# Routed experts in pairs of 64-row halves, one half in each 64 columns of the array

## The chip, the cores and the metric

One core of a Trainium2 chip runs the whole program; nothing is shared between cores. The time is device microseconds of one execution. The kernel before took a median of 813.33 us in 3 runs (813.2 to 814.99).

## What is computed

A transformer layer on 1024 tokens (8 batches of 128) of width 512, all in float32: `x = x + attention(layernorm(x), ctx)`, then `x = x + ffn(layernorm(x))`. The attention (32 heads, 8 key/value heads, rotary embedding) isn't touched. The feed-forward part is a mixture of 16 experts, of which each token uses 2, and a shared one:

```python
scores = softmax(xt @ router_w + router_b) + router_bias
# the 2 best of the 4 groups of experts, the 2 best experts in them: idx, gate
h = silu(xt @ w1 + b1) * (xt @ w2 + b2)      # for each expert: 512 -> 128
y = y + ge[:, None] * (h @ w3 + b3)          # 128 -> 512, with the token's gate
z = silu(xt @ sw1 + sb1) * (xt @ sw2 + sb2) @ sw3 + sb3
```

## The kernel before, in words

The program is written by hand for each engine, with semaphores between them (`pe`, `act`, `pool`, `dve`, `sp` in the code). The order on each engine is the order of its function. An AP is a view of a buffer; `bank[0..7]` are the eight PSUM banks of 128 partitions x 512 float32.

**Ahead of the routed part.** Attention runs until about 640 us, then come layer norm, router, the shared expert and the sorting of tokens by expert. Each token has two (token, expert) entries, 2048 in all. DVE counts the entries of each expert, rounds each count up to whole blocks of 128 rows (L1501, L1503: comparison with `tile_starts` and a sum), sums them up to first rows (`first_e`), gives every entry a slot, and splits it into `block_of` and `in_block` (L1512 to L1519). The number of blocks is fixed at its worst case, `NB = (2048 - 16) // 128 + 16 = 31`, whatever the routing is; blocks that no expert needs are computed as well. From one-hots of block and place (`block_hot`, L1516, 16 x 31 columns; `token_of`, whose parts ACT and POOL make, L1049, L1052, L1232; `place_hot`, L1521) 16 bf16 matmuls (L797) find which token stands in each row of each block: `token_i` for the gathers, `row_i` for the scatters. `expert_i` (L1535 to L1541) is each block's expert, read into a register by PE's `value_load` at L855; `expert_hot` is the one-hot of it that adds the biases. The weights of all 16 experts are kept in SBUF (`res`, 16 x (1024 + 512) columns); SP loads the last three experts from 674.8 us on (L518, L520).

**The routed loop** runs over the 31 blocks, in software-pipelined order. On PE, iteration i does:

1. `routed_turn(i+1)`: four 128x128 transposes of the next block's gathered rows (L811).
2. `routed_turn_h(i-1)`: one transpose of the previous block's h (L836).
3. `routed_inner(i)`: four float32 matmuls, stationary the turned rows (128x128), moving the expert's w1 and w2 (256 columns), L826; then one float32r matmul for the biases, L828. A float32 matmul appears in the trace as two records, each with a weight load.
4. `routed_out(i-1)`: one float32 matmul, stationary the turned h, moving w3 (512 columns), L845.

ACT copies turned rows to SBUF (`routed_copy(i+1)`, L1063) and computes silu (L1072). DVE copies the turned h (L1563), multiplies silu with the second half (L1576), and copies the product to SBUF (L1570). POOL issues one indirect gather (L1240, into 4 buffers) and one indirect scatter (L1249) in each iteration. Behind the loop, the rows are read back from DRAM (L554, L1079), scaled by gates and added (L1588, L1268), and stored (L561).

PSUM: the turned rows have banks 0 and 1, inner products 2 and 3, turned h 4 and 5, outputs 6 and 7; each alternates with i.

Of the kernel before, what the change touches and what calls it, by code (L numbers as in the profile page):

```python
# [21 lines left out]
AX_X = mybir.AxisListType.X  # L22
# [21 lines left out]
TOP = 2  # L44
NB = (TOP * T - NE) // P + NE
CONSTS = 15
BLOCKS_MAX = 32
RG = 4
# [75 lines left out]
def build(nc, x, ctx_in, pos, mask, wq, wkv, wo, rw, rb, rbias, w12, w3, b3, rope, iota, ident_in, out):  # L124
# [4 lines left out]
    with ExitStack() as stack:  # L129
        def sem(name):  # L130
            return stack.enter_context(nc.semaphore(f"s_{name}"))
# [69 lines left out]
        routed_h = at(37 * KB, "routed_h", [P, 2, P])  # L201
        routed_ht = at(38 * KB, "routed_ht", [P, 2, P])

        gates_t = [at((48 + 2 * h) * KB, f"gates_t{h}", [BLOCKS, HALF], F32R) for h in range(2)]
# [26 lines left out]
        sums_e = later("sums_e", [P, NE, NE])  # L231
        over_e = r3[:, :, :].rearrange("p b e -> p (b e)").rearrange("p (e b) -> p e b", b=B)
        blocks_e = later("blocks_e", [P, NE])
# [3 lines left out]
        earlier = later("earlier", [P, RG, RG])  # L237
        tile_starts = later("tile_starts", [P, B])
        block_starts = later("block_starts", [P, BLOCKS_MAX])
        block_no = later("block_no", [P, BLOCKS_MAX])  # L240
        tile_no = later("tile_no", [P, TOP, B])
# [4 lines left out]
        rank_gate = later("rank_gate", [P, TOP * B])  # L246
        expert_f = later("expert_f", [P, BLOCKS_MAX])
        expert_i = later("expert_i", [P, BLOCKS_MAX], I32)
        token_p = later("token_p", [P, BLOCKS_MAX])
# [3 lines left out]
        token_i = later("token_i", [P, BLOCKS_MAX], I32)  # L253
        expert_hot = later("expert_hot", [P, BLOCKS_MAX], F32R)
        b12 = later("b12", [P, 2 * P], F32R)
# [141 lines left out]
        b12_split = sem("b12_split")  # L397
        x_gathered = [sem(f"x_gathered{i}") for i in range(XBUF)]
        rt_turned = sem("rt_turned")
        rt_copied = sem("rt_copied")  # L400
# [164 lines left out]
        def _(pe):  # L565
# [234 lines left out]
            for b in range(TPH):  # L800
                shared_out(b)

            def routed_turn(i):

                pe.wait_ge(x_gathered[i % XBUF], 16 * (i // XBUF + 1))
                if i < 2:
                    pe.wait_ge(h_done, 3)
                else:
                    pe.wait_ge(rt_copied, i - 1)
                for c in range(C):  # L810
                    ins = pe.transpose(bank[i % 2][:, tile_cols(c)], gather_x[:, i % XBUF, tile_cols(c)], ident[:, :])  # L811
                ins.then_inc(rt_turned, 1)

            def routed_inner(i, e):

# [7 lines left out]
                dst = bank[2 + i % 2][:, 0:2 * P]  # L823
                w = res[:, bass.ds(e, 1), 0:2 * C * P].rearrange("p o (a c n) -> p (o a) c n", a=2, c=C)
                for c in range(C):
                    pe.matmul(dst.rearrange("p (a n) -> p a n", a=2), turned_x[:, i % 2, c, :], w[:, :, c, :],  # L826
                              start=c == 0, stop=False)
                pe.matmul(dst, expert_hot[:, i:i + 1].to_broadcast([P, P]), b12[:, :], start=False,  # L828
                          stop=True).then_inc(rt_inner, 1)

# [23 lines left out]
            for i in range(NB):  # L854
                e = pe.value_load(expert_i[0:1, i:i + 1], min_val=0, max_val=NE - 1)  # L855
# [12 lines left out]
        def _(act):  # L868
# [189 lines left out]
            def routed_copy(i):  # L1058
# [30 lines left out]
        def _(pool):  # L1089
# [114 lines left out]
            nc.gpsimd.tensor_scalar(earlier_e[:, :, :], earlier_e[:, :, :], 0.0, None, ALU.is_gt).then_inc(order_ready, 1)  # L1204
            ramp(tile_starts[:, :], [[P, B]]).then_inc(order_ready, 1)
            ramp(block_starts[:, :], [[P, BLOCKS_MAX]]).then_inc(order_ready, 1)
            ramp(block_no[:, :], [[1, BLOCKS_MAX]]).then_inc(order_ready, 1)
            ramp(tile_no[:, :, :], [[0, TOP], [1, B]]).then_inc(order_ready, 1)
# [63 lines left out]
        def _(dve):  # L1272
# [210 lines left out]
            for k in range(TOP):  # L1483
# [6 lines left out]
                if k == 0:  # L1490
# [16 lines left out]
            link(nc.vector.scalar_tensor_tensor(out=r2[:, :, :], in0=first_e[:, :].unsqueeze(1).to_broadcast([P, B, NE]),  # L1507
                                                scalar=float(P), in1=counts[:, 0:B, :], op0=ALU.mult, op1=ALU.add))
            own = sums_e[:, :, :].rearrange("p (k b) e -> p k b e", k=TOP)
# [6 lines left out]
            nc.vector.tensor_tensor(block_hot[:, :, 0:NB], block_of[:, :].unsqueeze(2).to_broadcast([P, TOP * B, NB]),  # L1516
                                    block_no[:, 0:NB].unsqueeze(1).to_broadcast([P, TOP * B, NB]),
                                    ALU.is_equal).then_inc(block_hot_ready, 1)
# [4 lines left out]
            for h in range(2):  # L1523
# [11 lines left out]
            link(nc.vector.tensor_tensor(end_e[:, :], first_e[:, :], blocks_e[:, :], ALU.add))  # L1535
            ended = block_hot[:, :, :].rearrange("p n i -> p (n i)")[:, 0:NB * NE].rearrange("p (i e) -> p i e", e=NE)
            link(nc.vector.tensor_tensor(ended, end_e[:, :].unsqueeze(1).to_broadcast([P, NB, NE]),
                                         block_no[:, 0:NB].unsqueeze(2).to_broadcast([P, NB, NE]), ALU.is_le))
            link(nc.vector.reduce_sum(expert_f[:, 0:NB], ended, AX_X))
            link(nc.vector.tensor_scalar(expert_f[:, 0:NB], expert_f[:, 0:NB], float(NE - 1), None, ALU.min))  # L1540
            link(nc.vector.tensor_copy(expert_i[:, 0:NB], expert_f[:, 0:NB]))  # L1541
            nc.vector.tensor_scalar(expert_hot[:, 0:NB], expert_f[:, 0:NB], own_row[:, :], None,
                                    ALU.is_equal).then_inc(experts_ready, 1)
# [21 lines left out]
            def routed_y_copy(i):  # L1565
# [4 lines left out]
                nc.vector.tensor_copy(routed_y[:, i % YBUF, :], bank[6 + i % 2][:, :]).then_inc(rt_y_copied, 1)  # L1570

            for i in range(NB):
# [83 lines left out]
```

## Time and profile before

| | |
|---|---|
| median of 3 runs | 813.33 us |
| the profiled execution, its time | 814.11 us |
| its span (first to last instruction) | 812.3 us |
| PE busy, share of the span | 92% |
| ACT, DVE, POOL busy | 37%, 73%, 38% |
| granted PE clock, mean of the span | 0.981 of full |
| routed loop, inner product 0 to the last one | 686.8 to 783.8 us |
| behind it, to the end | 28.5 us |

Durations come from that one execution. PE is the matmul stream, PEld the weight loads beside it; a matmul's duration is longer than its step, since matmuls are pipelined and their ends are modelled. "<-" names what ended an engine's idle time. The chain is the work that ended last, followed back from the end; each row of it is a step that the next one waited for.

### The profile page before, as it was taken

To read this page: it belongs to the slowest core of one execution; us is meant where nothing else is said; L and a number is where in the kernel's file an instruction comes from. 1 tells how busy PE (TensorE), PEld (TensorE's weight loads), DVE (VectorE), ACT (ScalarE), POOL (GpSimd) and SP (SyncE) were. 2 spreads that over 40 slices of the span, in tenths; PEclk is the share of its full clock that TensorE was granted. 3 is DMA by queue.
4 is the path that set the end of the run, shared out by engine and by line. 5 is a ranking of instruction groups with operands and counts; after the bars stand their busy time and mean duration, and the time that the engine had idled before them with its cause. 6 is when DMAs were issued, how large, how long until landed. Compare 5 with 4: busy or idle time off the path is not lost.

```text
span 812.3 us, 11239 instructions
## 1 busy us (share of the span) xinstructions
PE 748.7 (92%) x3771; PEld 619.2 (76%) x3771; DVE 592.5 (73%) x1003; ACT 299.7 (37%) x869; POOL 312.1 (38%) x298
## 2 busy tenths in 40 slices
PE   2989999999999999999999999999998979999980
PEld 2867887888788878878887887888776757777750
DVE  6789887886888698778869877886888586333335
ACT  2634434441543334244424434442444341222211
POOL 3573234331623343253315235322422413565532
PEclk9999999999999999999999999999999999999995
DMA  9120021002102010210101021002048405454528
GB/s 352 52 91 40 1 78 52 2 0 78 52 0 77 0 52 0 77 52 0 38 40 52 0 77 52 0 0 42 1 165 314 171 4 194 143 158 163 166 95 313
DMA packets 22723, 65.90 MB, mean 81 GB/s; under 512 B 5491, under 2 KB 5619, under 8 KB 20262
## 3 DMA queue, kind: packets, MB, share of 16 engines
q1 hardware_dynamic: 16582, 47.17, 15.9%
q0 software_dynamic: 4960, 16.26, 6.3%
q10 hardware_dynamic: 1152, 2.10, 0.7%
q8 instruction: 17, 0.28, 0.2%
q14 instruction: 12, 0.10, 0.0%
HBM read 53.19 MB, written 12.32 MB: 81 GB/s over the span
## 4 chain that ended last, share of the span: by engine, by line
PE 70%; DVE 19%; ACT 3%; issue 3%; POOL 2%; DMA 2%; ACTq 0%; DVEq 0%; POOLq 0%
PE bank_ps L568 16%; PE bank_ps L570 16%; PE bank_ps L569 16%; PE bank_ps L826 7%; PE bank_ps L672 4%; PE bank_ps L845 3%; PE bank_ps L680 3%; ACT sb_probs L963 2%; DVE sb_probs L1349 2%; DVE sb_rope_b L1320 2%; DVE sb_rope_b L1319 2%; DVE sb_capped L1328 2%; PE bank_ps L811 2%; DVE sb_rope_a L1318 2%; DVE sb_neg_max L1333 1%
## 5 line engine op out<-in xcount | busy, mean ns | idle before, releaser
L963 ACT ACTIVATE sb_probs<-sb_capped,sb_neg_max 128x128 f32<-128x128 f32 x256 | 99.8, 391 | 93.9 <-DVE sb_neg_max L1333 93.9
L1124 POOL TENSOR_TENSOR sb_q_t<-sb_rope_a,sb_rope_b 128x512 f32<-128x512 f32 x64 | 82.7, 1292 | 114.2 <-DVE sb_rope_b L1320 114.2
L568 PE MATMUL bank_ps<-sb_act_hi,sb_wq_lo 128*128 128x512 f32 x256 | 103.6, 405 | 0.1
L568 PE MATMUL bank_ps<-sb_wo_hi,sb_o_lo 128*128 128x512 f32 x256 | 101.6, 397 | 2.3 <-DVE sb_o_lo L1361 2.2
L570 PE MATMUL bank_ps<-sb_act_hi,sb_wq_hi 128*128 128x512 f32 x256 | 100.3, 392 | 0.0
L570 PE MATMUL bank_ps<-sb_wo_hi,sb_o_hi 128*128 128x512 f32 x256 | 99.8, 390 | 0.0
L569 PE MATMUL bank_ps<-sb_act_lo,sb_wq_hi 128*128 128x512 f32 x256 | 99.8, 390 | 0.0
L569 PE MATMUL bank_ps<-sb_wo_lo,sb_o_hi 128*128 128x512 f32 x256 | 99.7, 390 | 0.0
L1091 POOL TENSOR_TENSOR sb_wq_lo<-sb_wq_raw,sb_wq_hi 128x512 fp32r<-128x512 f32 x32 | 41.3, 1292 | 102.7 <-ACT sb_wq_hi L894 102.7
L971 ACT CAST sb_o_hi<-bank_ps 128x512 fp32r<-128x512 f32 x64 | 37.6, 588 | 116.5 <-PE bank_ps L570 116.4
L956 ACT CAST sb_probs_hi<-bank_ps 128x512 fp32r<-128x512 f32 x64 | 37.6, 587 | 98.3 <-PE bank_ps L680 98.3
L672 PEld LDWEIGHTS bank_ps<-sb_k_t,sb_q_t 128*128 128x128 f32 x512 | 67.2, 193 | 4.4
L1349 DVE TENSOR_TENSOR sb_probs<-sb_probs,sb_row_inv 128x512 f32<-128x512 f32 x64 | 67.7, 1057 | 2.2
L1091 POOL TENSOR_TENSOR sb_wo_lo<-sb_wo_raw,sb_wo_hi 128x512 fp32r<-128x512 f32 x32 | 41.8, 1335 | 70.3 <-ACT sb_wo_hi L902 70.3
L672 PE MATMUL bank_ps<-sb_k_t,sb_q_t 128*128 128x128 f32 x512 | 68.2, 277 | 0.0
L826 PE MATMUL bank_ps<-sb_res,sb_turned_x 128*128 x248 | 58.9, 380 | 0.0
L1318 DVE TENSOR_TENSOR sb_rope_a<-bank_ps,sb_cos_t 128x512 f32<-128x512 f32 x80 | 54.8, 685 | 4.5 <-POOL sb_q_t L1124 2.8
L568 PEld LDWEIGHTS bank_ps<-sb_wo_hi,sb_o_lo 128*128 128x128 f32 x256 | 48.1, 188 | 12.8 <-DVE sb_o_lo L1361 3.2
L1357 DVE TENSOR_TENSOR sb_acc<-sb_acc,bank_ps 128x512 f32<-128x512 f32 x64 | 43.9, 685 | 19.0 <-PE bank_ps L570 17.9
L570 PEld LDWEIGHTS bank_ps<-sb_act_hi,sb_wq_hi 128*128 128x128 f32 x256 | 48.0, 188 | 10.8
L1320 DVE TENSOR_TENSOR sb_rope_b<-bank_ps,sb_sin_t 64x512 f32<-64x512 f32 x80 | 55.4, 693 | 1.1
L570 PEld LDWEIGHTS bank_ps<-sb_wo_hi,sb_o_hi 128*128 128x128 f32 x256 | 48.1, 188 | 10.3
(235 smaller groups left out, 1591.6 us busy)
## 6 DMA issues: line engine op xcount, KB each, us to landing
sb_wq_raw<-wq SPq DMA_DIRECT2D x8, 1024.0 KB, 4.8
sb_wo_raw<-wo SPq DMA_DIRECT2D x8, 1024.0 KB, 4.8
sb_res<-w SPq DMA_DIRECT2D x16, 512.0 KB, 6.5
sb_wkv_raw<-wkv SPq DMA_DIRECT2D x8, 512.0 KB, 5.5
sb_res<-w SPq DMA_DIRECT2D x16, 256.0 KB, 7.1
sb_acc<-x SPq DMA_DIRECT2D x2, 1024.0 KB, 9.2
rows_scratch<-sb_q_t SPq DMA_DIRECT2D x8, 256.0 KB, 4.3
sb_gather_y<-y_scratch SPq DMA_DIRECT2D x8, 256.0 KB, 6.5
```

Source lines behind the costliest of these rows:

```text
L568: pe.matmul(out_ap, st_lo, mv_hi, start=first, stop=False)
L569: pe.matmul(out_ap, st_hi, mv_lo, start=False, stop=False)
L570: return pe.matmul(out_ap, st_hi, mv_hi, start=False, stop=last)
L672: ins = pe.matmul(bank[2 + s % 2][:, tile_cols(j)], q_t[:, j, tile_cols(s)], k_t[:, tile_cols(s)], start=True, stop=True)
L826: pe.matmul(dst.rearrange("p (a n) -> p a n", a=2), turned_x[:, i % 2, c, :], w[:, :, c, :], start=c == 0, stop=False)
L963: ins = nc.scalar.activation(probs[:, s % 2, j, :], capped[:, s % 2, j, :], ACT.Exp, bias=neg_max[:, s % 2, j:j + 1], scale=1.0, accum_out ...
L1091: return nc.gpsimd.tensor_tensor(dst, raw, hi.bitcast(F32), ALU.subtract)
L1124: nc.gpsimd.tensor_tensor(dst, rope_a[:, part, :], rope_b[:, part, :], ALU.add).then_inc(roped, 1)
L1318: nc.vector.tensor_tensor(rope_a[:, r, :], src[:, :], cos_t[:, half(h)], ALU.mult)
L1320: nc.vector.tensor_tensor(rope_b[0:D2, r, :], src[D2:P, :], sin_t[D2:P, half(h)], ALU.mult).then_inc(proj_read, 1)
L1349: nc.vector.tensor_tensor(probs[:, s % 2, :, :], probs[:, s % 2, :, :], row_inv[:, s % 2, :].unsqueeze(2).to_broadcast([P, J, P]), ALU.mul ...
L1357: nc.vector.tensor_tensor(acc[:, b, :], acc[:, b, :], bank[6 + b % 2][:, :], ALU.add).then_inc(out_added, 1)
```

## The change

`ROWS = 64`, `PARTS = 2`: an expert's rows are rounded up to 64, which makes at most `(2048 - 16) // 64 + 16 = 47` halves, in 24 pairs (`NB`), `NQ = 48` halves. A pair is still 128 rows; its two halves may belong to different experts. Half 0 takes its weights from `res`, at the register offset of its expert. For half 1, ACT copies its expert's w1 and w2 (1024 columns) to `part_w`, and DVE its w3 (512 columns) to `part_w3`, both with two buffers. The four inner matmuls become eight, each with 64 stationary columns, the second half's written to PSUM partitions 64 to 127; the output matmul becomes four, by column half and row half. Biases are added by one matmul of the full array as before, with a stationary operand `row_hot` that DVE spreads from two columns of `expert_hot`. Transposes stay.

```diff
+PARTS = 2
+ROWS = P // PARTS
+NB = -(-((TOP * T - NE) // ROWS + NE) // PARTS)
+NQ = NB * PARTS
+COPY_ACT = (1,)
+COPY_DVE = ()
+CONSTS = 13
+BLOCKS_MAX = NB
...
             def routed_inner(i, e):
...
+                pe.wait_ge(w_copied_act, len(COPY_ACT) * (i + 1))
+                if COPY_DVE:
+                    pe.wait_ge(w_copied_dve, len(COPY_DVE) * (i + 1))
+                own = res[:, bass.ds(e, 1), 0:2 * C * P].rearrange("p o (a c n) -> p (o a) c n", a=2, c=C)
                 for c in range(C):
-                    pe.matmul(dst.rearrange("p (a n) -> p a n", a=2), turned_x[:, i % 2, c, :], w[:, :, c, :],
-                              start=c == 0, stop=False)
-                pe.matmul(dst, expert_hot[:, i:i + 1].to_broadcast([P, P]), b12[:, :], start=False,
-                          stop=True).then_inc(rt_inner, 1)
+                    for x in range(PARTS):
+                        w = own if x == 0 else part_w[i % 2][x]
+                        pe.matmul(bank[2 + i % 2][part(x), 0:2 * P].rearrange("p (a n) -> p a n", a=2),
+                                  turned_x[:, i % 2, c, part(x)], w[:, :, c, :], start=c == 0, stop=False)
+                pe.wait_ge(rows_hot, i + 1)
+                pe.matmul(bank[2 + i % 2][:, 0:2 * P], row_hot[:, i % 2, :], b12[:, :], start=False, stop=True).then_inc(rt_inner, 1)
...
             def routed_out(i, e):
...
-                pe.matmul(bank[6 + i % 2][:, :], routed_ht[:, i % 2, :],
-                          res[:, bass.ds(e, 1), 2 * C * P:2 * C * P + E].rearrange("p o n -> p (o n)"),
-                          start=True, stop=True).then_inc(rt_out, 1)
+                pe.wait_ge(w3_copied, i + 1)
+                own = res[:, bass.ds(e, 1), 2 * C * P:RES].rearrange("p o n -> p (o n)")
+                for n in range(2):
+                    cols = slice(n * E // 2, (n + 1) * E // 2)
+                    for x in range(PARTS):
+                        w3_part = own if x == 0 else part_w3[i % 2][x]
+                        ins = pe.matmul(bank[6 + i % 2][part(x), cols], routed_ht[:, i % 2, part(x)], w3_part[:, cols],
+                                        start=True, stop=True)
+                ins.then_inc(rt_out, 1)
...
+            def routed_weights(i):
+
+                if i == 0:
+                    act.wait_ge(experts_ready, 1)
+                    act.wait_ge(res_loaded, NE * 32)
+                    act.wait_ge(h2_ready, 4)
+                    act.wait_ge(tokens_found, 1)
+                if i == 1:
+                    act.wait_ge(y_ready, B)
+                if i >= 2:
+                    act.wait_ge(rt_inner, i - 1)
+                for x in COPY_ACT:
+                    n = i * PARTS + x
+                    e = act.value_load(expert_i[0:1, n:n + 1], min_val=0, max_val=NE - 1)
+                    nc.scalar.copy(part_w[i % 2][x][:, :, :, :].rearrange("p a c n -> p (a c n)"),
+                                   res[:, bass.ds(e, 1), 0:2 * C * P].rearrange("p o n -> p (o n)")).then_inc(w_copied_act, 1)
+
+            routed_weights(0)
             routed_copy(0)
             for i in range(NB):
                 if i + 1 < NB:
                     routed_copy(i + 1)
+                    routed_weights(i + 1)
                 act.wait_ge(rt_inner, i + 1)
...
-            link(nc.vector.tensor_tensor(over_e[:, :, :], counts[:, B, :].unsqueeze(2).to_broadcast([P, NE, B]),
-                                         tile_starts[:, :].unsqueeze(1).to_broadcast([P, NE, B]), ALU.is_gt))
-            link(nc.vector.reduce_sum(blocks_e[:, :], over_e[:, :, :], AX_X))
+            link(nc.vector.tensor_scalar(blocks_e[:, :], counts[:, B, :], 0.5 * (ROWS - 1), 1.0 / ROWS, ALU.add, ALU.mult))
+            link(nc.vector.tensor_scalar(blocks_e[:, :], blocks_e[:, :], ROUND, None, ALU.add))
+            link(nc.vector.tensor_scalar(blocks_e[:, :], blocks_e[:, :], ROUND, None, ALU.subtract))
...
+            def routed_w3(i):
...
+                for x in range(1, PARTS):
+                    n = i * PARTS + x
+                    e = dve.value_load(expert_i[0:1, n:n + 1], min_val=0, max_val=NE - 1)
+                    ins = nc.vector.tensor_copy(part_w3[i % 2][x][:, :], res[:, bass.ds(e, 1), 2 * C * P:RES].rearrange("p o n -> p (o n)"))
+                ins.then_inc(w3_copied, 1)
+
+            def spread_hot(i):
...
+                nc.vector.tensor_copy(row_hot[:, i % 2, :].rearrange("p (x n) -> p x n", x=PARTS),
+                                    expert_hot[:, i * PARTS:(i + 1) * PARTS].unsqueeze(2).to_broadcast([P, PARTS, ROWS])
+                                    ).then_inc(rows_hot, 1)
+
+            dve.wait_ge(experts_ready, 1)
+            routed_weights(0)
+            spread_hot(0)
             for i in range(NB):
+                if i + 1 < NB:
+                    spread_hot(i + 1)
                 if i > 0:
                     routed_ht_copy(i - 1)
+                if i + 1 < NB:
+                    routed_weights(i + 1)
+                routed_w3(i)
```

With `COPY_DVE` empty, DVE's `routed_weights` returns at once. The experts' numbers and one-hots are made for 48 halves (`ended`, 48 x 16 columns), the tokens' one-hots for 24 pairs.

## Rows read from the trace of the kernel before

**Rows 1.** The page: busy engines, and the chain that ended last by engine

```profile
PE 748.7 (92%) x3771; PEld 619.2 (76%) x3771; DVE 592.5 (73%) x1003; ACT 299.7 (37%) x869; POOL 312.1 (38%) x298
...
PE 70%; DVE 19%; ACT 3%; issue 3%; POOL 2%; DMA 2%; ACTq 0%; DVEq 0%; POOLq 0%
```

**Rows 2.** Windows: length, PE, PEld, DVE, ACT, POOL busy, PEclk, DMA share, GB/s

```profile
0.00:640.00 640.00, 606.87 (x3078) 511.46 (x3079) 509.80 (x816) 255.49 (x778) 239.19 (x227) 1.00 0.17 60
...
686.80:783.80 97.00, 96.67 (x477) 74.69 (x475) 35.16 (x91) 25.91 (x60) 52.99 (x54) 1.00 0.46 147
783.80:812.30 28.50, 4.25 (x15) 2.37 (x14) 13.93 (x18) 2.95 (x5) 8.79 (x7) 0.64 0.69 249
```

**Rows 3.** The chain, one block of the routed loop: start us, us, what

```profile
703.06 1.73 PE bank_ps L826 x8
704.79 0.12 PE bank_ps L828
704.90 0.86 PE bank_ps L845 x2
705.76 0.44 PE bank_ps L811 x4
706.20 0.11 PE bank_ps L836
```

**Rows 4.** Windows (columns of rows 2), ten blocks; groups of the loop, busy and mean

```profile
732.50:765.00 32.50, 32.50 (x162) 25.16 (x161) 11.80 (x31) 8.64 (x21) 19.58 (x21) 1.00 0.52 160
...
L1063 ACT COPY sb_turned_x<-bank_ps 128x512 f32<-128x512 f32 x27 | 15.8, 586 | 27.5 <-PE bank_ps L811 27.5
```

**Rows 5.** Timeline of PE and PEld; records of L826 (min/median/max ns); chain, last block

```profile
655.03 0.39 PE L568 MATMUL bank_ps<-sb_act_hi,sb_ew_lo 128*128 128x512 f32 x1
655.03 0.19 PEld L569 LDWEIGHTS bank_ps<-sb_act_lo,sb_ew_hi 128*128 128x128 f32 x1
...
L826 PE MATMUL bank_ps<-sb_res,sb_turned_x x248: 379/379/478, 686.8 to 785.4; 128*128 x124
...
783.93 1.86 PE bank_ps L826 x8
```

**Rows 6.** Timeline of PE where 16-column products follow 128-column ones

```profile
644.15 0.39 PE L570 MATMUL bank_ps<-sb_act_hi,sb_ew_hi 128*128 128x512 f32 x1
644.38 0.40 PE L568 MATMUL bank_ps<-sb_act_hi,sb_rw_lo 128*16 128x512 f32 x1
644.61 0.40 PE L569 MATMUL bank_ps<-sb_act_lo,sb_rw_hi 128*16 128x512 f32 x1
```

**Rows 7.** Single lines (min/median/max ns), landing of L520; chain at block 0

```profile
L894 ACT CAST sb_wq_hi<-sb_wq_raw x32: 614/623/626, 22.7 to 539.5; 128x512 fp32r<-128x512 f32 x32
...
L1291 DVE TENSOR_SCALAR sb_q_t<-sb_acc,sb_mean_var,sb_rstd x16: 515/546/1486, 13.7 to 640.5; 128x512 f32<-128x512 f32 x16
...
L855 PEldq TENSOR_LOAD <-sb_expert_i x31: 295/300/507, 682.3 to 781.6; - x31
...
L520 SPq DMA_DIRECT2D sb_res<-w x16: 432/450/741, 599.0 to 677.7; - x16
...
DMA to landing us min/median/max: 3.7/7.1/11.8
...
686.99 1.73 PE bank_ps L826 x8
```

**Rows 8.** Timeline of DVE, POOL and PE while slots and tokens are found

```profile
663.21 0.29 DVE L1501 TENSOR_TENSOR sb_r<-bank_ps,sb_tile_starts 128x128 f32<-128x128 f32 x1
...
666.01 0.17 DVE L1512 TENSOR_SCALAR sb_block_of<-sb_slots 128x16 f32<-128x16 f32 x1
...
666.64 0.68 DVE L1516 TENSOR_TENSOR sb_block_hot<-sb_block_of,sb_block_no 128x496 f32<-128x496 f32 x1
...
667.46 3.15 POOL L1232 TENSOR_TENSOR sb_token_of<-sb_block_hot,sb_tile_no 128x496 bf16<-128x496 f32 x1 [11.29 <-DVE sb_block_hot L1516]
...
670.71 0.84 PE L797 MATMUL bank_ps<-sb_token_of,sb_place_hot 128*128 128x93 bf16 x16 [2.78 <-POOL sb_token_of L1232]
```

More of the change, by code:

```diff
@@ L44 @@
 TOP = 2
-NB = (TOP * T - NE) // P + NE
-CONSTS = 15
-BLOCKS_MAX = 32
+PARTS = 2
[6 more added lines that the diff above has]
+BLOCKS_MAX = NB
 RG = 4
@@ L202, in build @@
         routed_ht = at(38 * KB, "routed_ht", [P, 2, P])
+        homes = ((39,), (52,))
+        part_w = [[None] + [at(first * KB, f"part_w{i}{x}", [P, 2, C, P]) for x, first in enumerate(homes[i], 1)] for i in range(2)]
+        part_w3 = [[None] + [at((first + 4) * KB, f"part_w3{i}{x}", [P, E]) for x, first in enumerate(homes[i], 1)] for i in range(2)]
+        ended = at(56 * KB, "ended", [P, NQ, NE])
+        row_hot = at(108 * KB, "row_hot", [P, 2, P], F32R)
         gates_t = [at((48 + 2 * h) * KB, f"gates_t{h}", [BLOCKS, HALF], F32R) for h in range(2)]
@@ L231, in build @@
         sums_e = later("sums_e", [P, NE, NE])
-        over_e = r3[:, :, :].rearrange("p b e -> p (b e)").rearrange("p (e b) -> p e b", b=B)
         blocks_e = later("blocks_e", [P, NE])
@@ L237, in build @@
         earlier = later("earlier", [P, RG, RG])
-        tile_starts = later("tile_starts", [P, B])
-        block_starts = later("block_starts", [P, BLOCKS_MAX])
-        block_no = later("block_no", [P, BLOCKS_MAX])
+        part_no = later("part_no", [P, NQ])
         tile_no = later("tile_no", [P, TOP, B])
@@ L246, in build @@
         rank_gate = later("rank_gate", [P, TOP * B])
-        expert_f = later("expert_f", [P, BLOCKS_MAX])
-        expert_i = later("expert_i", [P, BLOCKS_MAX], I32)
+        expert_f = later("expert_f", [P, NQ])
+        expert_i = later("expert_i", [P, NQ], I32)
         token_p = later("token_p", [P, BLOCKS_MAX])
@@ L253, in build @@
         token_i = later("token_i", [P, BLOCKS_MAX], I32)
-        expert_hot = later("expert_hot", [P, BLOCKS_MAX], F32R)
+        expert_hot = later("expert_hot", [P, NQ], F32R)
         b12 = later("b12", [P, 2 * P], F32R)
@@ L398, in build @@
         x_gathered = [sem(f"x_gathered{i}") for i in range(XBUF)]
+        w_copied_act = sem("w_copied_act")
+        w_copied_dve = sem("w_copied_dve")
+        w3_copied = sem("w3_copied")
+        rows_hot = sem("rows_hot")
         rt_turned = sem("rt_turned")
@@ L801, in _, with part @@
                 shared_out(b)
+            def part(x):
+                return slice(x * ROWS, (x + 1) * ROWS)
             def routed_turn(i):
@@ L822, in routed_inner @@
                     pe.wait_ge(rt_h, i - 1)
-                dst = bank[2 + i % 2][:, 0:2 * P]
-                w = res[:, bass.ds(e, 1), 0:2 * C * P].rearrange("p o (a c n) -> p (o a) c n", a=2, c=C)
+                pe.wait_ge(w_copied_act, len(COPY_ACT) * (i + 1))
+                if COPY_DVE:
+                    pe.wait_ge(w_copied_dve, len(COPY_DVE) * (i + 1))
+                own = res[:, bass.ds(e, 1), 0:2 * C * P].rearrange("p o (a c n) -> p (o a) c n", a=2, c=C)
                 for c in range(C):
-                    pe.matmul(dst.rearrange("p (a n) -> p a n", a=2), turned_x[:, i % 2, c, :], w[:, :, c, :],
-                              start=c == 0, stop=False)
-                pe.matmul(dst, expert_hot[:, i:i + 1].to_broadcast([P, P]), b12[:, :], start=False,
-                          stop=True).then_inc(rt_inner, 1)
+                    for x in range(PARTS):
[4 more added lines that the diff above has]
+                pe.matmul(bank[2 + i % 2][:, 0:2 * P], row_hot[:, i % 2, :], b12[:, :], start=False, stop=True).then_inc(rt_inner, 1)
             def routed_turn_h(i):
@@ L854, in _ @@
             for i in range(NB):
-                e = pe.value_load(expert_i[0:1, i:i + 1], min_val=0, max_val=NE - 1)
+                e = pe.value_load(expert_i[0:1, i * PARTS:i * PARTS + 1], min_val=0, max_val=NE - 1)
                 if i + 1 < NB:
@@ L1204, in _ @@
             nc.gpsimd.tensor_scalar(earlier_e[:, :, :], earlier_e[:, :, :], 0.0, None, ALU.is_gt).then_inc(order_ready, 1)
-            ramp(tile_starts[:, :], [[P, B]]).then_inc(order_ready, 1)
-            ramp(block_starts[:, :], [[P, BLOCKS_MAX]]).then_inc(order_ready, 1)
-            ramp(block_no[:, :], [[1, BLOCKS_MAX]]).then_inc(order_ready, 1)
+            ramp(part_no[:, :], [[1, NQ]]).then_inc(order_ready, 1)
             ramp(tile_no[:, :, :], [[0, TOP], [1, B]]).then_inc(order_ready, 1)
@@ L1507, in _ @@
             link(nc.vector.scalar_tensor_tensor(out=r2[:, :, :], in0=first_e[:, :].unsqueeze(1).to_broadcast([P, B, NE]),
-                                                scalar=float(P), in1=counts[:, 0:B, :], op0=ALU.mult, op1=ALU.add))
+                                                scalar=float(ROWS), in1=counts[:, 0:B, :], op0=ALU.mult, op1=ALU.add))
             own = sums_e[:, :, :].rearrange("p (k b) e -> p k b e", k=TOP)
@@ L1516, in _ @@
             nc.vector.tensor_tensor(block_hot[:, :, 0:NB], block_of[:, :].unsqueeze(2).to_broadcast([P, TOP * B, NB]),
-                                    block_no[:, 0:NB].unsqueeze(1).to_broadcast([P, TOP * B, NB]),
+                                    part_no[:, 0:NB].unsqueeze(1).to_broadcast([P, TOP * B, NB]),
                                     ALU.is_equal).then_inc(block_hot_ready, 1)
@@ L1535, in _ @@
             link(nc.vector.tensor_tensor(end_e[:, :], first_e[:, :], blocks_e[:, :], ALU.add))
[L1536 to L1542, printed above, removed]
+            link(nc.vector.tensor_tensor(ended[:, :, :], end_e[:, :].unsqueeze(1).to_broadcast([P, NQ, NE]),
+                                         part_no[:, 0:NQ].unsqueeze(2).to_broadcast([P, NQ, NE]), ALU.is_le))
+            link(nc.vector.reduce_sum(expert_f[:, 0:NQ], ended[:, :, :], AX_X))
+            link(nc.vector.tensor_scalar(expert_f[:, 0:NQ], expert_f[:, 0:NQ], float(NE - 1), None, ALU.min))
+            link(nc.vector.tensor_copy(expert_i[:, 0:NQ], expert_f[:, 0:NQ]))
+            nc.vector.tensor_scalar(expert_hot[:, 0:NQ], expert_f[:, 0:NQ], own_row[:, :], None,
                                     ALU.is_equal).then_inc(experts_ready, 1)
@@ L1570, in routed_y_copy, with routed_weights @@
                 nc.vector.tensor_copy(routed_y[:, i % YBUF, :], bank[6 + i % 2][:, :]).then_inc(rt_y_copied, 1)
+            def routed_weights(i):
+                if not COPY_DVE:
+                    return
+                if i == 0:
+                    dve.wait_ge(res_loaded, NE * 32)
+                    dve.wait_ge(h2_ready, 4)
+                if i == 1:
+                    dve.wait_ge(y_ready, B)
+                if i >= 2:
+                    dve.wait_ge(rt_inner, i - 1)
+                for x in COPY_DVE:
+                    n = i * PARTS + x
+                    e = dve.value_load(expert_i[0:1, n:n + 1], min_val=0, max_val=NE - 1)
+                    nc.vector.tensor_copy(part_w[i % 2][x][:, :, :, :].rearrange("p a c n -> p (a c n)"),
+                                          res[:, bass.ds(e, 1), 0:2 * C * P].rearrange("p o n -> p (o n)")).then_inc(w_copied_dve, 1)
@@ new lines, in routed_w3 @@
+            def routed_w3(i):
+                if i == 0:
+                    dve.wait_ge(experts_ready, 1)
+                    dve.wait_ge(res_loaded, NE * 32)
+                if i == 1:
+                    dve.wait_ge(y_ready, B)
+                if i >= 2:
+                    dve.wait_ge(rt_out, i - 1)
+                for x in range(1, PARTS):
+                    n = i * PARTS + x
+                    e = dve.value_load(expert_i[0:1, n:n + 1], min_val=0, max_val=NE - 1)
+                    ins = nc.vector.tensor_copy(part_w3[i % 2][x][:, :], res[:, bass.ds(e, 1), 2 * C * P:RES].rearrange("p o n -> p (o n)"))
+                ins.then_inc(w3_copied, 1)
@@ new lines, in spread_hot @@
+            def spread_hot(i):
+                if i == 0:
+                    dve.wait_ge(experts_ready, 1)
+                if i >= 2:
+                    dve.wait_ge(rt_inner, i - 1)
+                nc.vector.tensor_copy(row_hot[:, i % 2, :].rearrange("p (x n) -> p x n", x=PARTS),
+                                    expert_hot[:, i * PARTS:(i + 1) * PARTS].unsqueeze(2).to_broadcast([P, PARTS, ROWS])
+                                    ).then_inc(rows_hot, 1)
+            dve.wait_ge(experts_ready, 1)
```

## Prediction

> **What bounds the kernel now.** I read the page first: PE is busy 92% of the span, and the chain that ended last is 70% PE [rows 1]. The change touches only the routed part, so I cut the span into stages [rows 2]. Up to 640 us is attention, which the diff leaves alone. From 686.8 to 783.8 us lies the loop over the routed blocks, with PE busy 96.67 of 97.00 us at full granted clock. Behind it come 28.5 us in which the last block drains, the result rows are gathered and the output is stored.
>
> The chain of waits through one block of that loop [rows 3] has nothing but PE in it: inner products 1.73 us (8 records of 256 columns, 0.216 us each), bias 0.12, output product 0.86 (2 records of 512 columns), four transposes of gathered rows 0.44, one transpose of h 0.11; together 3.26, and block follows block every 3.25 us. In ten blocks (32.5 us) PE is busy 32.50 us, ACT only 8.64, DVE 11.80, POOL 19.58 [rows 4]. So a block costs PE's streaming time and nothing else. All 31 blocks run whatever the routing is: 31 x 3.25 = 100.75 us.
>
> **The change part by part.** *Fewer blocks.* 47 halves at most make 24 pairs in place of 31 blocks. If a pair cost what a block costs, the loop would lose 7 x 3.25 = 22.75 us. The gathers and scatters fall from 31 to 24 each too; POOL, at 1.96 us a block, isn't the bound and gives nothing back on the path.
>
> *The inner and output products.* Every float32 matmul becomes two of 64 stationary columns, one for each half of the array. A float32 matmul is two records, first and second pass [rows 3], so a pair has 16 records of 256 columns for the inner product where 8 stood, and 8 of 256 for the output where 2 of 512 stood (the same as 4 of 256). No row of before shows two column halves at work, so I bound it. Lower end: both halves stream throughout together, 8 and 4 units of 0.216, 1.73 and 0.86 us as now; a pair takes 3.25. Upper end: nothing overlaps, 16 and 8 units, 3.46 and 1.73 us; a pair takes 3.25 + 1.73 + 0.87 = 5.85. I take the value for a queue that issues in the order of the program, as in every row of before: A's second pass waits for A's first (same half of the array), B's first pass starts beside A's second, B's second passes beside the next A's first. Each half then streams without a pause, but B runs one record behind, which every group pays once at its end: 9 units (1.94 us) and 5 units (1.08 us). That is +0.22 and +0.22, so a pair takes 3.25 + 0.44 = 3.69 us, and 24 of them 88.6 us. The Trainium skill (TensorE: Matmul & The Clock Gate, Part 3 on row and column tiling) states matmuls on different tiles start about 4 ns apart and gives 2.38x for three column tiles of 512 columns; no run here shows that yet.
>
> *Weight loads.* They double in number and halve in columns. Today a load takes 0.19 us and starts together with the matmul before it [rows 5], so it hides under the 0.216 us of streaming; where it had nothing to hide under, as at 783.93 us, the eight inner records took 1.86 us in place of 1.73 [rows 5], 0.13 us for one load of 128 columns. I take nothing for them: below zero isn't possible, the upper bound is in the rivals.
>
> *Changes between full array and halves.* Four in each pair: into the inner product, out for the bias, into the output product, out for the transposes. The nearest rows are where the router's 16-column products follow 128-column ones: starts at 644.15, 644.38 and 644.61 us, the same 0.23 us step before and at the change [rows 6]. So I take zero. Here a rule speaks against the change: the Trainium skill (TensorEngine Tiling (Array Packing), Key Properties) says changing the tiling mode drains TensorE. By rows 6 the trace doesn't show it; what it would cost is among the rivals.
>
> *ACT.* It gains a copy of 1024 columns, SBUF to SBUF, in each pair. A 512-column one took 0.62 us [rows 7]; twice the columns is at most 1.24 us, I take 1.15. ACT then has 0.86 + 1.15 = 2.0 us of a 3.69 us period. In its order the copy stands between the next block's turned rows and this block's silu. It waits for an inner product long done and ends, behind PE's turn and the copy of turned rows (0.59 us [rows 4]), about 0.44 + 0.1 + 0.6 + 1.15 = 2.3 us into the period, before the inner product (0.55 + 1.94 + 0.12 = 2.6 us in) asks for silu. Hidden; were it longer by over 0.3 us, h's transpose and then PE would move. *DVE* gains a 512-column copy (0.55 us by the 512-column SBUF operation of [rows 7]) and the spread of 128 expert columns (about 0.29, the 128-column operations of [rows 8]): 1.18 + 0.84 = 2.0 us of 3.69, hidden as well. Register loads on both, 0.30 us each on PE today [rows 7], run in the queue while an earlier instruction computes. PE gets three more waits a pair, for things finished a period ahead: zero.
>
> *Ahead of the loop.* POOL's token product shrinks from 496 to 384 columns, 3.15 us to 2.44, and PE stood 2.78 us waiting for it [rows 8]; the one-hot ahead of it goes from 0.68 to 0.54. The comparison and the sum that count blocks per expert (0.29 each [rows 8]) become three operations on 16 columns, which take 0.17 [rows 8]: nothing. So the token matmuls start about 0.85 us sooner. The experts' numbers take 768 columns in place of 496, at the same rate twice +0.37 us, on a DVE with slack. But inner product 0, at 686.99 us today [rows 7], gets a new condition: ACT must wait until all experts' weights have landed, read a register, copy weights (0), and only then copy turned rows (0), which stand behind it. The last load is issued at 677.7 us and lands after 7.1 us [rows 7], about 684.9; then some 0.05 to wake, 0.47 for the register (0.30 [rows 7] and its check), 1.15, 0.1, 0.6 and 0.1, in all 2.5, give 687.4, where PE itself would be there at 686.1. So the gain of 0.85 is lost and the start is 0.5 later. Bounds: -0.8 (nothing of it shows) to +4 (the load's longest landing, 11.8 us [rows 7], falls on the last).
>
> *The end* keeps its form: 28.5 us.
>
> **Sum.** -22.75 + 24 x 0.44 + 0.5 = -11.7 us against the profiled span of 812.3 (that execution took 814.11 us; the median of the three runs is 813.33). On the median: 813.33 - 11.7 = 801.6 us. About 0.3% (2.4 us) is what a measurement of this kernel can tell from no change.
>
> **The rivals.** *1. The loads come into the open (ends slower).* Place: each change between the halves inside a group, 7 in the inner product and 3 in the output product. If a load can only start when the matmul right before it starts, as every load of before does [rows 5], then B's first load begins when A's second pass begins, though B could stream at once. Price: e for each change, 10e a pair, 240e in all; half of the 0.13 us of a 128-column load is 0.065: +15.6 us, so 801.6 + 15.6 = 817.2 us; with the whole 0.13, 832.8. Decides from e = 11.7/240 = 0.049 us. For: rows 5. Against: in before there is one place to load into ahead of time, the two halves have one each, so the old order may come from that alone. The same Part 3 of the Trainium skill lists loads as overlapping running matmuls only where the row groups differ, and they don't here; elsewhere on the page a free background buffer is enough. Chance 0.26, of it 0.08 faster (small e), 0.08 within 0.3%, 0.10 slower.
>
> *2. Each mode change drains PE.* Place: the four changes. Price: what a record lasts beyond its step, 0.379 - 0.216 = 0.163 us; 96 x 0.163 = 15.6 us, 817.2 us. Against: rows 6. Decides from 0.12 us a change. Chance 0.08 (0.06 slower, 0.02 same).
>
> *3. The halves don't run together; the change doesn't do what it says.* Float32 is in two passes and the array may take one stream for it. 24 x 5.85 = 140.4 us, +39.7 + 0.5: 853.5 us. Nothing in the rows excludes it, they show no two matmuls streaming at once. Chance 0.14.
>
> *4. No lag.* B doesn't pay its record: 24 x 3.25; -22.3 us, 791.1 us. For it passes of the two halves would have to overtake each other. Chance 0.08.
>
> **How the numbers follow.** The forecast has 0.44 and gives 801.6. Faster: 0.44 + 0.08 + 0.08 = 0.60; same 0.08 + 0.02 = 0.10; slower 0.10 + 0.06 + 0.14 = 0.30. The range reaches from below rival 4 (789) to 826, that is rival 1 with e up to 0.10, or rivals 1 and 2 in part; out of it are rival 3 and the last of rival 1. The forecast's own range, by the bounds of start and ACT, is 799 to 806.
>
> **What would show it.** In the profile after, the chain through a pair should read 1.94 for 16 inner records, 1.08 for 8 of the output, and pairs should follow every 3.69 us; inner records should start in twos. Steps of 0.216 throughout and a period near 5.85 is rival 3. Gaps of 0.05 to 0.13 us ahead of each B record with its load starting beside A's second pass is rival 1. A gap only at the bias, at the first inner record, at the first output record and at the first transpose is rival 2. A period set by ACT or DVE, with PE idle on the weight copy, would break my claim that those are hidden. An inner product 0 away from 687.4 us shows the start mis-sized. If PE isn't over 95% busy in the loop, the argument fails at its base.

## The result, and the profile after

The change makes the kernel faster: a median of 807.7 us (806.9 to 809.35, 4 runs) against 813.44 us (813.2 to 814.99, 4 runs), ratio 0.9928 with a 95% interval of 0.9914 to 0.9942. That is 5.7 us gained, about half of the 11.7 forecast. The profiled execution is the slowest of the four: it took 809.35 us, its span is 807.5.

First the windows: the stretch ahead of the loop, the loop from the first inner product to the last, the rest (columns as in [rows 2]), and ten pairs out of the middle of the loop.

```profile
640.00:688.35 48.35, 39.27 (x203) 29.15 (x202) 35.04 (x86) 16.30 (x28) 12.46 (x11) 0.96 0.32 119
688.35:778.00 89.65, 89.39 (x675) 51.68 (x677) 41.01 (x111) 43.63 (x69) 38.38 (x39) 0.98 0.37 118
778.00:807.50 29.50, 5.24 (x39) 2.51 (x35) 15.22 (x20) 2.95 (x5) 8.49 (x7) 0.66 0.64 240
...
716.56:755.60 39.04, 39.04 (x302) 22.60 (x300) 18.97 (x51) 19.13 (x30) 19.64 (x20) 1.00 0.43 134
```

Ten pairs take 39.04 us, 3.90 each, where ten blocks took 32.50 [rows 4] and 3.69 a pair was forecast. PE is still "busy" in all of it: the busy share can't tell a streaming array from one that stands in a pause. The chain of waits, one pair of the kernel after, can; it answers to [rows 3] (L844 inner product, L847 bias, L869 output, L825 and L854 transposes):

```profile
720.58 1.88 PE bank_ps L844 x16
722.45 0.31 PE bank_ps L847
722.77 1.01 PE bank_ps L869 x8
723.78 0.59 PE bank_ps L825 x4
724.37 0.11 PE bank_ps L854
```

The step of each of the four groups behind a change of array mode is longer than in [rows 3]: 1.88 against 1.73, 0.31 against 0.12, 1.01 against 0.86, 0.59 against 0.44, that is +0.15, +0.19, +0.15, +0.15. The one transpose that follows other transposes is still 0.11. Nothing else grew: 3.25 + 0.64 = 3.89. So twice as many matmul records in halves cost no streaming time at all, and the four changes of mode cost all the difference. The timeline of PE in the same pair, at the end of the inner product, shows how the halves run, and the first of the four steps out of them:

```profile
721.85 0.38 PE L844 MATMUL bank_ps<-sb_res,sb_turned_x 128*64 x1
721.86 0.38 PE L844 MATMUL bank_ps<-sb_part_w,sb_turned_x 128*64 128x256 f32 x1
722.07 0.38 PE L844 MATMUL bank_ps<-sb_res,sb_turned_x 128*64 x1
722.08 0.38 PE L844 MATMUL bank_ps<-sb_part_w,sb_turned_x 128*64 128x256 f32 x1
722.38 0.38 PE L847 MATMUL bank_ps<-sb_b,sb_row_hot 128*128 128x256 f32 x1
```

The two halves' records start 0.01 us apart and both step by 0.22: half 1 isn't one record behind, as I had it. From the last pair to the full-array bias the start is 0.31 us away. On the weight loads (PEld) of the same instant, the load for the bias stands here:

```profile
722.38 0.19 PEld L847 LDWEIGHTS bank_ps<-sb_b,sb_row_hot 128*128 128x128 f32 x1 [0.39 <-issue]
```

It starts with its own matmul, not ahead of it as the loads of [rows 5] do. The same holds for the first load of each of the other three groups behind a change.

At the start of the loop the chain reads (ACTq is ACT's queue; L1102 is the register load, L1103 the weight copy, L1087 the copy of turned rows):

```profile
676.37 9.39 DMA sb_res<-w
685.77 0.03 ACTq L1095
...
685.83 0.47 ACTq L1102
...
686.68 0.35 ACT sb_part_w L1103
...
687.63 0.59 ACT sb_turned_x L1087
...
688.35 3.56 PE bank_ps L844 x16
```

Inner product 0 starts at 688.35 and takes 3.56 us, not 1.88. The windows around its start show why (PEclk is the last column but two):

```profile
686.10:688.30 2.20, 0.02 (x1) 0.00 (x0) 1.51 (x5) 1.62 (x3) 1.17 (x1) 0.99 0.05 9
688.30:691.30 3.00, 2.95 (x14) 1.76 (x16) 0.43 (x1) 1.34 (x2) 0.00 (x0) 0.50 0.26 81
```

PE stood still for 2.2 us, then worked at half the granted clock, 1.2 GHz, for 3 us. In the kernel before there was no such pause and the clock stood at its upper level there.

On the profiled spans the account is: start of inner product 0, 686.99 to 688.35, +1.36 us; from it to the last one, 96.94 us to 90.34 (778.69 - 688.35), -6.60; behind, 28.37 to 28.81, +0.44; in all -4.80, the difference of 812.3 and 807.5. The -6.60 is seven steps from block to block fewer, 7 x 3.24 = -22.7; the other 22 longer by 0.64 each, +14.1; and the first step, from inner product 0 to inner product 1, 4.90 us in place of 2.94, +1.96, of which 1.68 is the clock (3.56 - 1.88).

### The profile page after: what moved, and what is told of

Its sections match the earlier page's. It is cut to its first block, busy times and chain, and to the rows that moved or that the text cites. A ratio compares the mean times of both kernels' runs of the same rounds, so it can differ in the third digit from the quotient of the medians.

```text
span 807.5 us, 11825 instructions
## 1 busy us (share of the span) xinstructions
PE 740.7 (92%) x3995; PEld 595.2 (74%) x3995; DVE 601.7 (75%) x1031; ACT 318.4 (39%) x879; POOL 298.5 (37%) x282
## 4 chain that ended last, share of the span: by engine, by line
PE 68%; DVE 20%; ACT 4%; issue 3%; DMA 3%; POOL 2%; SPq 0%; ACTq 0%; DVEq 0%; POOLq 0%
PE bank_ps L579 16%; PE bank_ps L581 16%; PE bank_ps L580 16%; PE bank_ps L844 6%; PE bank_ps L683 4%; PE bank_ps L869 3%; PE bank_ps L691 3%; ACT sb_probs L987 2%; DVE sb_probs L1390 2%; DVE sb_rope_b L1361 2%; DVE sb_rope_b L1360 2%; DVE sb_capped L1369 2%; DVE sb_rope_a L1359 2%; PE bank_ps L825 2%; DVE sb_neg_max L1374 1%
## 5 line engine op out<-in xcount | busy, mean ns | idle before, releaser
L1361 DVE TENSOR_TENSOR sb_rope_b<-bank_ps,sb_sin_t 64x512 f32<-64x512 f32 x80 | 55.5, 694 | 1.1
L1360 DVE TENSOR_TENSOR sb_rope_b<-bank_ps,sb_sin_t 64x512 f32<-64x512 f32 x80 | 54.7, 684 | 1.1
```

The lines of the kernel that those rows point to most:

```text
L1360: nc.vector.tensor_tensor(rope_b[D2:P, r, :], src[0:D2, :], sin_t[0:D2, half(h)], ALU.mult)
L1361: nc.vector.tensor_tensor(rope_b[0:D2, r, :], src[D2:P, :], sin_t[D2:P, half(h)], ALU.mult).then_inc(proj_read, 1)
```

## The experiments

Theory D: each change between full array and halves makes PE drain, 0.15 to 0.19 us. The runs can test when the pauses come; what PE does in them is taken up below. Its rival W: the pauses come from the new waits, or from the start of any new group. The first four runs stand on the kernel after.

**Bias first.** `start=True` and `stop` move accordingly; the sum is the same.

```diff
+                pe.wait_ge(rows_hot, i + 1)
+                pe.matmul(bank[2 + i % 2][:, 0:2 * P], row_hot[:, i % 2, :], b12[:, :], start=True, stop=False)
                 for c in range(C):
                     for x in range(PARTS):
...
-                pe.wait_ge(rows_hot, i + 1)
-                pe.matmul(bank[2 + i % 2][:, 0:2 * P], row_hot[:, i % 2, :], b12[:, :], start=False, stop=True).then_inc(rt_inner, 1)
+                ins.then_inc(rt_inner, 1)
```

> The bias matmul of the full array moves ahead of the inner products, beside the transposes: two changes of array mode in a pair in place of four. Theory D (each change drains PE, 0.163 us): the period falls from 3.90 to 3.90 - 2 x 0.163 = 3.57 us, the time by 24 x 0.33 = 7.8 us, to about 799.9. Theory W (the pauses come from the three new waits of PE, or from weight loads of a new group that aren't fetched ahead, whatever the mode): as many groups as before, period 3.8 to 3.9, time 805.5 to 808.

799.38 us (798.49 to 800.59), ratio to the kernel before 0.9821 (0.9804 to 0.9838). The chain of this kernel (L842 is the bias, L846 inner, L870 output):

```profile
727.98 0.11 PE bank_ps L855
728.09 0.12 PE bank_ps L842
728.21 1.88 PE bank_ps L846 x16
730.09 0.86 PE bank_ps L870 x8
730.95 0.59 PE bank_ps L825 x4
```

The bias, now behind transposes of the full array, is back at 0.12, the output product, now behind the inner product in the same mode, at 0.86. The two groups that still follow a change keep their 0.15. The period is 3.56; the number of groups and of waits is unchanged. So the pauses go with the changes of mode, as D has it, and D's 799.9 us is met within 0.5 us.

**The waits at the top of the iteration.** The waits on `w_copied_act`, `rows_hot` and `w3_copied` stand ahead of `routed_turn(i + 1)`.

> PE's three new waits stand at the top of an iteration and no longer ahead of the inner, bias and output products; nothing else changes. Theory D (drain at mode changes): period stays 3.90 us, bias step 0.31, output 1.01. Theory W (the waits stop the fetching of weight loads): the four pauses of 0.15 to 0.19 us shrink, period 3.3 to 3.5, time about 797.

809.17 us in one run, steps 1.88, 0.31, 1.01, 0.59 as in the kernel after, though no new wait stands right ahead of the inner, bias and output products any more. W's first half, the waits, is out; its second, any new group, fell with the kernel before this one.

**One half after the other.**

```diff
-                for c in range(C):
-                    for x in range(PARTS):
+                for x in range(PARTS):
+                    for c in range(C):
```

> Inner product with all four matmuls of half 0, then all four of half 1, in place of alternating. Theory Q (the queue starts matmuls in program order, a matmul of the other half can start beside only the one that is running): overlap is lost but for the one seam, the inner product takes about 7 x 0.43 + 0.15 = 3.2 us in place of 1.88, period about 5.2, time about 840. Theory L (each half has a queue of its own that looks ahead): inner stays 1.88, time 807.

829.56 us, inner product 2.79 us: neither. In the timeline of this kernel half 1's first record starts 0.93 us behind half 0's, beside the fifth of half 0's eight:

```profile
726.14 1.29 PE L844 MATMUL bank_ps<-sb_res,sb_turned_x 128*64 x5
727.07 0.43 PE L844 MATMUL bank_ps<-sb_part_w,sb_turned_x 128*64 128x256 f32 x1
...
727.76 1.24 PE L844 MATMUL bank_ps<-sb_part_w,sb_turned_x 128*64 128x256 f32 x5
```

When half 1 began, three records of half 0 (the sixth to the eighth) stood ahead of it in the program and hadn't started. So PE looks ahead past waiting records of the other half, here past three and not past seven; how far in general isn't shown. The order A, B, A, B of the change is what makes the overlap whole. My premise of strict program order between passes is wrong by just this.

**The output product as two matmuls of 512 columns.**

```diff
-                for n in range(2):
-                    cols = slice(n * E // 2, (n + 1) * E // 2)
+                for n in range(1):
+                    cols = slice(0, E)
```

> Output product as two matmuls of 512 moving columns, one for each half, in place of four of 256. By my lag of one record (as predicted) it would take 0.43 x 3 = 1.28 us against 1.08 for the four. If both halves start together as in the profile after, it takes 1.01 us as now, period 3.90, time within 1 us of 807.7.

808.55 us, output step 1.01 (4 records). The lag isn't there, and cutting the output product into two lots of 256 columns gains nothing.

**Which matmuls change the mode.** [Rows 6] had shown no pause between 128 and 16 columns. Five kernels ask why. Each is the kernel before with one more matmul in a block, of no use to the result, into unused columns of a bank, here with 16 columns in float32r; the others have another number of columns, or `.bitcast(F32)` on both operands.

```diff
+                pe.matmul(bank[4 + i % 2][0:16, 2 * P:4 * P], b12[:, 0:16], b12[:, :], start=True, stop=True)
                 pe.matmul(dst, expert_hot[:, i:i + 1].to_broadcast([P, P]), b12[:, :], start=False,
                           stop=True).then_inc(rt_inner, 1)
```

> The kernel before with one more float32r matmul in each of the 31 blocks, between inner product and bias: 16 stationary columns, 256 moving ones, into a spare corner of a bank. Added work of no use. If any change of mode drains: +0.11 + 2 x 0.163 = +0.43 us a block, +13.5 us. If 16 columns don't drain, as the router rows of before say: +0.11 a block, +3.3 us, about 817.

> The same with 64 stationary columns, float32r. If a change to halves drains by itself: period 3.25 + 0.11 + 0.33 = 3.69 us, +13.5 us. If it takes float32 or a matmul at column 64: +0.11, period 3.36, about 817.

> The same with 128 stationary columns: the control, no change of mode. Period 3.25 + 0.11 = 3.36 us, about 817 us by every theory.

> The same with 64 stationary columns and float32 (two records of 256 columns, 0.43 us). If a change to halves drains by itself, in float32: period 3.25 + 0.43 + 0.33 = 4.01. If only a matmul at column 64 does it: 3.68, about 827 us.

> As e10_before_64_float32 with 16 stationary columns in place of 64, float32. If float32 in fewer than 128 columns is what changes the mode (the float32r matmuls of e5 and e6 didn't pause): the same two pauses, 0.15 ahead of it and 0.19 at the bias, period about 4.03 us, 837 to 838 us. If it is the 64-column tile alone: 3.25 + 0.43 = 3.68, about 827.

The three in float32r took 817.32 (16 columns), 817.77 (64) and 815.71 us (128), one run each, beside 811.64 of the kernel before on that chip; in the chain all three have steps of 0.12 for the added matmul and 0.12 for the bias, period 3.36. In float32 it was 837.72 us with 64 columns (beside the same 811.64) and 835.45 with 16 (beside 813.5, the median of the kernel before on its chip), one run each. The chains (L828 added, L829 bias), 64 columns in float32r, then in float32:

```profile
728.76 0.12 PE bank_ps L828
728.87 0.12 PE bank_ps L829
728.99 0.86 PE bank_ps L846 x2
```

```profile
728.09 0.58 PE bank_ps L828 x2
728.67 0.32 PE bank_ps L829
728.98 0.86 PE bank_ps L846 x2
```

0.58 is 0.43 of streaming and a pause of 0.15, 0.32 is 0.12 and a pause of 0.20; with 16 columns 0.54 and 0.31. So it takes neither half 1's place nor two halves at work: a float32 matmul of 16 or 64 columns pauses on both sides, a float32r one of the same size doesn't. With 128 columns float32 doesn't either: in [rows 3] the bias, behind the float32 inner product, and the float32 output product behind it have 0.12 and 0.86. I read this as a mode that float32 matmuls of few columns have and float32r ones haven't; why isn't shown. The router's matmuls of [rows 6] are float32r; they couldn't show a pause.

**What the pause is made of.** That PE drains isn't shown; another cause fits as well. Here is the bias (L829) with the 64 columns ahead of it in float32r, then in float32:

```profile
728.60 0.19 PEld L829 LDWEIGHTS bank_ps<-sb_b,sb_expert_hot 128*128 128x128 f32 x1
728.71 0.28 PE L829 MATMUL bank_ps<-sb_b,sb_expert_hot 128*128 128x256 f32 x1
```

```profile
728.60 0.18 PEld L829 LDWEIGHTS bank_ps<-sb_b,sb_expert_hot 128*128 128x128 f32 x1 [0.39 <-issue]
728.60 0.39 PE L829 MATMUL bank_ps<-sb_b,sb_expert_hot 128*128 128x256 f32 x1
```

Without a pause the load starts 0.11 us ahead of its matmul, with one it starts together with it. And the pause is about as long as that load. In the kernel after, the first loads behind the four changes take 0.13, 0.19, 0.13 and 0.14 us, in all 0.59, where the pauses are 0.15, 0.19, 0.15 and 0.15, in all 0.64. Ahead of the added float32 matmul the load takes 0.13 us with 64 columns and 0.09 with 16, the pause 0.15 and 0.11. So most of the pause may be the first weight load, which isn't fetched ahead across a change; a drain that only holds the load back would look the same, and no run tells them apart.

**An earlier start.** ACT reads pair 0's register ahead of waiting for the weights, and copies its turned rows first.

```diff
                 if i == 0:
                     act.wait_ge(experts_ready, 1)
-                    act.wait_ge(res_loaded, NE * 32)
...
                     e = act.value_load(expert_i[0:1, n:n + 1], min_val=0, max_val=NE - 1)
+                    if i == 0:
+                        act.wait_ge(res_loaded, NE * 32)
...
-            routed_weights(0)
             routed_copy(0)
+            routed_weights(0)
```

> Of the kernel after: for pair 0, ACT reads the register before it waits for the weights, and copies turned rows 0 ahead of weights 0. Theory S (the start is set by the landing of the last weights, then 0.9 us of register load, 1.04 weights, 0.59 rows; and PE's 2.2 us of idling there also cost it the clock in inner product 0, 3.56 us in place of 1.88): inner product 0 starts near 687.1 in place of 688.35, and runs at full clock if the shorter pause doesn't lower it: -1.3 to -3 us, 804.7 to 806.4. Rival (the clock falls whatever happens there, at that phase of the program): inner 0 stays 3.56, -1.3 at most.

804.76 us (804.14 to 806.16), ratio 0.9901 (0.988 to 0.9922), 2.9 us below the kernel after (2.6 when each is taken against the kernel before of its own series; the intervals of the two ratios overlap). In its chain PE goes from the last transpose straight into inner product 0:

```profile
684.81 0.44 PE bank_ps L825 x4
685.25 1.88 PE bank_ps L844 x16
```

1.88 is full speed: without the pause the clock didn't fall, so it doesn't fall whatever happens there. But a pause doesn't always cost it. At this place PE stood still for 2.2 us in the kernel after, and in the profiled executions of the experiments for 2.9 (bias first), 1.9 (waits at the top), 1.9 (output in 512 columns) and 3.2 us (one half after the other). In the first four of these the clock then went to half for some 3 us; in the last, with the longest pause, it stayed at its upper level (1.00 from 688.3 to 691.3 us), and inner product 0 took 2.86 us beside 2.79 in the later pairs. So the 1.68 us of the kernel after are what one execution lost; when a pause costs the clock stays open. Of the 3.1 us by which inner 0 starts earlier, the edit isn't the whole: the last weights landed near 683.6 us in this execution (issued 675.2, landing after 8.4), 2.2 earlier than in the one of the kernel after. The share of each wasn't separated.

**Both, and then the spread of pair 0's expert columns too.**

> Bias first and the earlier start together. If they add, 7.8 + 1.3 to 3: 797 to 798.6 us, below before and after. If a shorter pair makes ACT the bound (copy of rows, weights and silu, 1.9 us of 3.57), the gain of the bias is cut and PE shows idle time ahead of h's transpose.

798.24 us (796.49 to 799.07), ratio 0.9809 (0.9789 to 0.9829). That lies in the forecast range, but is only 1.1 us below bias first alone, less than the 2.9 of the start by itself, and the times of the two kernels overlap. The chain at the start runs through DVE now: the bias of pair 0 comes first and waits for DVE's `row_hot`, which stands behind the gates (L1599). PE stood still there for 1.6 us and kept its clock:

```profile
686.67 0.43 DVE sb_rank_gate L1599
687.12 0.04 DVE sb_row_hot L1652
...
687.65 0.36 PE bank_ps L842
```

So the last kernel spreads pair 0's columns right behind the experts' one-hot:

```diff
                                     ALU.is_equal).then_inc(experts_ready, 1)
+            dve.wait_ge(experts_ready, 1)
+            nc.vector.tensor_copy(row_hot[:, 0, :].rearrange("p (x n) -> p x n", x=PARTS),
+                                  expert_hot[:, 0:PARTS].unsqueeze(2).to_broadcast([P, PARTS, ROWS])).then_inc(rows_hot, 1)
...
-            spread_hot(0)
```

> As e9_first_and_start, and DVE spreads the expert columns of pair 0 right behind the experts' one-hot, no longer behind the last adds of the shared expert and the gates. In e9 the chain at the start ran through that spread: bias 0 at 687.65 us, while PE was free at 685.6. Theory S: the start moves to 685.3 to 686, -1.7 to -2.4 us, about 796. Rival (the weights of pair 0, landed and copied, are just as late): less than 0.5 us.

797.62 us (797.15 to 798.24), ratio to before 0.9805 (0.9791 to 0.9818). Bias 0 moved from 687.65 to 686.50 and is held by the landing of the weights (685.09) and their copy now. The start moved by 1.15 us, not by the 1.7 to 2.4 of the forecast, and the median by 0.6: that lies between the forecast and its rival. By times this can't be told from the kernel ahead of it. It is the fastest of the study, 15.9 us below before and some 10 below the change as it was made.

## Why the prediction was wrong

The direction and the bound were right, the size was not: -11.7 us forecast, -5.7 measured. The range (789 to 826) held it. By the steps:

- *Fewer blocks*, -22.75 us: right; 24 pairs, each with a block's streaming time.
- *The inner and output products*, 9 and 5 units, +0.44 us a pair: wrong. The lower end was the truth, 8 and 4 units. The premise that records issue strictly in program order failed; e3 shows a limited look-ahead, e4 no lag. Term mis-sized by 24 x 0.44 = 10.6 us, to the bad side.
- *Changes between full array and halves*, zero: **this is the step that failed most.** They cost 0.64 us a pair, 24 x 0.64 = 15.4 us. Rival 2 had them at 0.163 each, and measured were 0.15 to 0.19. That price came from what a record lasts beyond its step, and the ends of records are modelled: no run ties it to the pause, so its closeness may be luck. The rule beside it, the Trainium skill's (TensorEngine Tiling (Array Packing), Key Properties), is that changing the mode drains TensorE; the trace agrees that each change costs PE time, and doesn't show whether by a drain. I set it aside for rows 6, which are of another data type. A row argues against a rule only if it is of the kind that the rule speaks of; nothing told me that the router's float32r matmuls were in a column mode at all.
- *Weight loads*, nothing: right inside a group (0.14 us each, hidden, steps of 0.216). Rival 1, which had them come into the open between the halves, is out. But at each change of mode the load starts only with its matmul, and the first loads make up 0.59 us a pair: zero may have been wrong there, for loads in the open would be most of the 0.64 us.
- *ACT and DVE*, hidden: right; 19.1 and 19.0 us busy in ten pairs of 39.0. The weight copy takes 1.05 us (forecast 1.15), DVE's 0.56 (0.55).
- *Ahead of the loop*, +0.5 us: mis-sized. From the landing to the start I had 2.5 us and it took 2.58; but I took the median of all landings, 7.1 us, for the last one. In the kernel before, the last six took 4.7, 5.2, 6.8, 7.1, 7.7 and 8.7 us, longer from one to the next, so the trace had 8.7 for this very load; in the kernel after it took 9.39. And I put nothing down for the clock behind a pause there: 3.56 - 1.88 = 1.68 us more in the profiled execution.
- *The end*: +0.44 us instead of 0. Most of it is changes of mode again: in the last pair the bias takes 0.32 us in place of 0.12 and the output product of the pair before it 1.04 in place of 0.87.

The two big errors lay on opposite sides, so the total looks better than its terms. The rivals had each been priced alone; the truth was nearest to rivals 2 and 4 together, and by my own terms that sum is -22.75 + 0.5 + 15.6 = -6.7 us, 806.7, against 807.7 measured. That this is so close is in part luck: it has 0.5 us for the start, where the profiles show 1.36 and 1.68 more for the clock. With measured sizes the terms of the profiles close at -4.8 us, as told above: -22.7 + 14.1 + 1.96 + 1.36 + 0.44. A period set by ACT or DVE, and rival 3, are excluded by the chain.

## What to carry to other kernels

Two float32 matmuls of 64 stationary columns, in the two halves of the array and issued alternately, ran at the price of one. Each passage between these and full-array matmuls cost 0.15 to 0.2 us, so first sort the work by mode (here the bias went to the other full-array matmuls and gave 8 us of 808 for no other cost), and count such passages before forecasting. When unknown terms are independent, price their combinations too, not each rival against the central case only. And when a start hangs on the last of a row of loads, take the landing of that one, not the median.

## What the runs showed of the hardware that was not expected

- The pause at a change of mode hangs on the data type: none around float32r matmuls of 16 or 64 columns, around float32 ones 0.11 (16 columns) or 0.15 us (64) ahead and 0.19 to 0.20 behind. It is about as long as the first weight load behind the change.
- The look-ahead to the other half is finite: with half 0's eight records in one run, half 1 began beside the fifth.
- In the pause at a change PE counts as busy (39.04 of 39.04 us); only the steps of the chain, compared group by group, show it.
- Ahead of inner product 0 the clock fell to half for some 3 us after pauses of 1.9, 1.9, 2.2 and 2.9 us, and stayed up after one of 3.2 us and one of 1.6.
